# The DMAs that exchange the halves of K and Q are issued by ScalarE on its own queue

## The chip, the cores and the metric

The program runs on all 8 cores of one Trainium2 chip at once, the same program on every core with its own share of the data. The metric is the device time of the slowest core in microseconds. A core has TensorE (PE, matmuls into PSUM banks), VectorE (DVE), ScalarE (ACT), GpSimd (POOL) and SyncE (SP, which here only issues DMAs). Each engine works through its own list in order, and semaphores order the engines among each other.

## What is computed

One transformer layer: layer norm and attention with 32 query heads on 8 key/value heads, weights held as 4-bit codes with a scale per group of 128 channels, rotary position encoding; then layer norm and a gated feed-forward part. Cut to what matters:

```python
# x: (2, 512, 512); HIDDEN 512, NH 32, NKV 8, HD 128, GS 128, FFN 1792
w = (codes - 8) * jnp.repeat(scales, GS, axis=0)          # for q, k, v, o
q, k, v = h @ wq, h @ wk, h @ wv                           # h = layernorm(x)
re = xe * cos - xo * sin; ro = xo * cos + xe * sin          # rope on q and k
attn = softmax(q @ k.T * HD ** -0.5 + causal mask)
x = x + (attn @ v).reshape(b, s, NH * HD) @ wo
nx = layernorm(x); nx = nx * lax.rsqrt(mean(nx ** 2) + 1e-5) * ln_w
x = x + (silu(nx @ gate.T) * (nx @ up.T)) @ down.T
```

## The kernel before

Cores 0 to 3 hold one sequence of the batch, cores 4 to 7 the other. Each core owns a quarter of the 512 tokens as queries (128 of them) and computes K and V for all 512. The attention runs in eight rounds g, one for each key/value head with its four query heads; each engine has a written-out list of steps (SP_STEPS, POOL_STEPS, ACT_STEPS, DVE_STEPS, PE_STEPS), in which step.X@g is step X of round g. Steps of several rounds are interleaved, and an engine never passes a step that waits.

A round takes these steps. SyncE loads the codes of K, Q, V and of the output weights with their scales (load.K, load.Q, load.V, load.O) into codes_in, which has two slots by the parity of g, so a load waits for the conversion of round g - 2. GpSimd converts K and Q (convert, L375), ScalarE V. TensorE projects each of K, Q, V in four blocks of 128 input channels (project.K0 to project.K3, L827 for Q, L831 for K and V), which alternate between two PSUM banks. As each block has its own scale, ScalarE takes block 0 and 2 out of PSUM with the scale into part (scaled, L561 and L564), VectorE adds block 1 and 3 to that into pair (paired, L670 and L674), and add_pairs (L388, GpSimd for K, VectorE for Q and V) adds the two halves into acc. A projection waits until the bank before the last is emptied.

Rope needs the two halves of the 128 partitions of K and Q exchanged. SyncE does this by two DMAs from acc to swapped (swap, L488 and L489), one for each half, after acc is set and rope_sum of the round before has read swapped. Then cosine (L424, acc times the cosine into roped), sine (L399, swapped times the sine) and rope_sum (L431). After that: scores (TensorE, L840), masked with the row minimum (VectorE, L684), exp (ScalarE, L571), recip (VectorE, L691), normed (GpSimd, L410), turn (TensorE transposes, L849), copy_pt (ScalarE, L579), values (L871), copy_o (L594), and out (L879), four a round of two matmuls each, with weights that VectorE dequantizes (weigh, L699, four a round). turn_v and copy_v do the same for V. Behind the last round come the second norm and the feed-forward part in 12 units; each weight unit from the third on is split into a high and a low part (split_hi, split_lo).

SyncE's list holds loads and swaps together; a part of it:

```python
load.V@4 load.V@3 swap.Q@1 load.O@0 load.V@5 swap.K@2 load.K@5 load.Q@4 swap.Q@2 load.O@1 swap.K@3 load_ffn@3
swap.Q@3 load.Q@5 load.O@2 load.K@6 swap.K@4 swap.Q@4 load.Q@6 load.O@3 swap.K@5 load.K@7 load.V@7 swap.Q@5
```

Of the kernel before, what the change touches and what calls it, by code (L numbers as in the profile page):

```python
# [60 lines left out]
def in_order(text):  # L61
# [12 lines left out]
    convert.K@1 convert.K@2 add_pairs.K@0 cosine.K@0 convert.Q@1 sine.K@0 rope_sum.K@0 cosine.Q@0 add_pairs.K@1
    convert.Q@2 cosine.K@1 convert.K@3 cosine.Q@1 sine.K@1 normed.0@0 rope_sum.K@1 normed.1@0 add_pairs.K@2 normed.2@0
    cosine.K@2 convert.Q@3 normed.3@0 cosine.Q@2 normed.0@1 convert.K@4 convert.K@5 sine.K@2 rope_sum.K@2 normed.1@1
    normed.2@1 add_pairs.K@3 cosine.K@3 convert.Q@4 sine.K@3 normed.3@1 normed.0@2 cosine.Q@3 rope_sum.K@3
    add_pairs.K@4 convert.Q@5 normed.1@2 normed.2@2 normed.3@2 cosine.K@4 normed.0@3 cosine.Q@4 normed.1@3
    add_pairs.K@5 convert.K@6 sine.K@4 normed.2@3 rope_sum.K@4 normed.3@3 cosine.K@5 convert.Q@6 sine.K@5 rope_sum.K@5
    normed.0@4 normed.1@4 cosine.Q@5 normed.2@4 add_pairs.K@6 convert.Q@7 convert.K@7 normed.3@4 normed.0@5 normed.1@5  # L80
    cosine.K@6 cosine.Q@6 sine.K@6 rope_sum.K@6 add_pairs.K@7 cosine.K@7 normed.2@5 normed.3@5 cosine.Q@7 normed.0@6
    sine.K@7 rope_sum.K@7 normed.1@6 normed.2@6 normed.3@6 normed.0@7 normed.1@7 normed.2@7 normed.3@7""")
ACT_STEPS = in_order("""
    scaled.K0@0 scaled.K2@0 scaled.Q0@0 scaled.Q2@0 scaled.V0@0 scaled.V2@0 scaled.K0@1 convert.V@1 scaled.K2@1
    convert.V@2 scaled.Q0@1 scaled.Q2@1 scaled.V0@1 scaled.V2@1 exp.0@0 scaled.K0@2 exp.1@0 scaled.K2@2 exp.2@0
    scaled.Q0@2 copy_v@0 convert.V@3 scaled.Q2@2 copy_pt.0@0 scaled.V0@2 copy_pt.1@0 exp.3@0 scaled.V2@2 copy_pt.2@0
    scaled.K0@3 copy_pt.3@0 exp.0@1 scaled.K2@3 scaled.Q0@3 exp.1@1 exp.2@1 scaled.Q2@3 copy_o.1@0 copy_v@1
    copy_pt.0@1 scaled.V0@3 scaled.V2@3 convert.V@4 exp.3@1 scaled.K0@4 scaled.K2@4 copy_pt.1@1 copy_pt.2@1
    scaled.Q0@4 copy_pt.3@1 exp.0@2 exp.1@2 scaled.Q2@4 copy_o.1@1 scaled.V0@4 copy_v@2 exp.2@2 copy_pt.0@2
    scaled.V2@4 exp.3@2 scaled.K0@5 copy_pt.1@2 copy_pt.2@2 scaled.K2@5 copy_pt.3@2 convert.V@5 exp.0@3 scaled.Q0@5  # L90
    exp.1@3 exp.2@3 copy_v@3 scaled.Q2@5 scaled.V0@5 copy_o.1@2 copy_pt.0@3 copy_pt.1@3 scaled.V2@5 exp.3@3
    copy_pt.2@3 scaled.K0@6 exp.0@4 scaled.K2@6 copy_pt.3@3 exp.1@4 exp.2@4 scaled.Q0@6 copy_v@4 scaled.Q2@6
    copy_pt.0@4 copy_o.1@3 convert.V@6 copy_pt.1@4 exp.3@4 exp.0@5 scaled.V0@6 exp.1@5 copy_pt.2@4 scaled.V2@6
    scaled.K0@7 copy_pt.3@4 exp.2@5 scaled.K2@7 scaled.Q0@7 copy_o.1@4 convert.V@7 copy_v@5 scaled.Q2@7 exp.3@5
    copy_pt.0@5 copy_pt.1@5 scaled.V0@7 copy_pt.2@5 exp.0@6 copy_pt.3@5 exp.1@6 exp.2@6 scaled.V2@7 copy_o.1@5
    copy_v@6 copy_pt.0@6 exp.3@6 copy_pt.1@6 copy_pt.2@6 exp.0@7 copy_pt.3@6 exp.1@7 exp.2@7 copy_o.1@6 copy_v@7
    exp.3@7 copy_pt.0@7 copy_pt.1@7 copy_pt.2@7 copy_pt.3@7 copy_o.0@7 copy_o.1@7 table.Sqrt@0 split_hi.4@0 z.hi@0
    y.root@0 table.Silu@0 silu.0@0 silu.1@0 h_hi.0@0 y.keep@0 split_hi.6@0 split_hi.7@0 h_hi.1@0 silu.2@0
    split_hi.10@0 split_hi.11@0 silu.3@0 h_hi.2@0 h_hi.3@0""")
DVE_STEPS = in_order("""  # L100
    paired.K1@0 paired.K3@0 paired.Q1@0 paired.Q3@0 paired.V1@0 paired.V3@0 add_pairs.Q@0 paired.K1@1 add_pairs.V@0
    paired.K3@1 paired.Q1@1 sine.Q@0 paired.Q3@1 rope_sum.Q@0 paired.V1@1 masked.0@0 add_pairs.Q@1 paired.V3@1
    masked.1@0 masked.2@0 paired.K1@2 recip.0@0 recip.1@0 add_pairs.V@1 paired.K3@2 sine.Q@1 paired.Q1@2 recip.2@0
    rope_sum.Q@1 paired.Q3@2 masked.3@0 paired.V1@2 masked.0@1 recip.3@0 weigh.0@0 paired.V3@2 add_pairs.Q@2
    masked.1@1 paired.K1@3 recip.0@1 weigh.1@0 masked.2@1 paired.K3@3 add_pairs.V@2 recip.1@1 weigh.2@0 paired.Q1@3
    sine.Q@2 recip.2@1 paired.Q3@3 add_pairs.Q@3 paired.V1@3 rope_sum.Q@2 masked.3@1 paired.V3@3 weigh.3@0 paired.K1@4
    recip.3@1 weigh.0@1 weigh.1@1 paired.K3@4 weigh.2@1 masked.0@2 masked.1@2 recip.0@2 add_pairs.V@3 paired.Q1@4
    sine.Q@3 recip.1@2 paired.Q3@4 masked.2@2 rope_sum.Q@3 recip.2@2 paired.V1@4 masked.3@2 paired.V3@4 recip.3@2
    add_pairs.Q@4 masked.0@3 masked.1@3 paired.K1@5 weigh.3@1 masked.2@3 add_pairs.V@4 recip.0@3 paired.K3@5 recip.1@3
    weigh.0@2 weigh.1@2 recip.2@3 paired.Q1@5 weigh.2@2 paired.Q3@5 weigh.3@2 masked.3@3 paired.V1@5 sine.Q@4  # L110
    add_pairs.Q@5 rope_sum.Q@4 recip.3@3 paired.V3@5 weigh.0@3 masked.0@4 masked.1@4 paired.K1@6 add_pairs.V@5
    masked.2@4 sine.Q@5 paired.K3@6 recip.0@4 recip.1@4 weigh.1@3 weigh.2@3 recip.2@4 paired.Q1@6 masked.3@4
    rope_sum.Q@5 paired.Q3@6 masked.0@5 recip.3@4 masked.1@5 add_pairs.Q@6 weigh.3@3 recip.0@5 recip.1@5 paired.V1@6
    paired.V3@6 masked.2@5 paired.K1@7 add_pairs.V@6 weigh.0@4 sine.Q@6 paired.K3@7 recip.2@5 rope_sum.Q@6 masked.3@5
    weigh.1@4 paired.Q1@7 paired.Q3@7 weigh.2@4 recip.3@5 masked.0@6 masked.1@6 add_pairs.Q@7 recip.0@6 weigh.3@4
    weigh.0@5 weigh.1@5 recip.1@6 masked.2@6 paired.V1@7 weigh.2@5 recip.2@6 masked.3@6 sine.Q@7 rope_sum.Q@7
    recip.3@6 weigh.3@5 paired.V3@7 masked.0@7 masked.1@7 add_pairs.V@7 weigh.0@6 recip.0@7 masked.2@7 recip.1@7
# [928 lines left out]
```

## Time and profile before

| what | value |
|---|---|
| median of 3 runs (lowest, highest) | 202.9 us (201.55, 205.01) |
| profiled execution: time, span of the slowest core (core 0) | 201.4 us, 199.6 us |
| spans of the eight cores | 192.0 to 199.6 us |
| busy on core 0: PE, DVE, ACT, POOL | 83%, 76%, 52%, 54% of the span |
| TensorE busy on core 0, 120 to 160 us | 39.68 us |
| HBM read | 42.50 MB, 214 GB/s over the span |
| DMAs of L488 and L489, swapped<-acc | 32 of 128 KB |

The start up to some 18 us loads and normalizes x and brings the first codes. The eight rounds follow to about 160 us, then the feed-forward part. A stretch's busy time is what an engine worked in it; the granted clock is a share of TensorE's full speed of 2.4 GHz, so that 0.77 over 10 us is a mean over time at 1.2 and at 2.4 GHz. Idle time in brackets names what ended it.

### The profile page before, as it was taken

The numbers are of one execution on the slowest core, as the hardware profiler recorded it, in microseconds if no ns is written. First come the engines' busy times: TensorE is split into PE (matmuls) and PEld (weight loads), VectorE is DVE, ScalarE is ACT, GpSimd is POOL, SyncE is SP. The second block draws the span as 40 slices with busy tenths as digits, with TensorE's granted clock in tenths as the row PEclk, the third lists the DMA queues.
The fourth block names the chain that finished last, engine by engine and source line by source line (L and its number), as shares of the span: only waits on it lengthen the run. The fifth ranks groups of instructions, "written<-read, shape, count | busy, mean of one in ns | idle before, by whom it ended". The sixth has DMA issues, their size and how long they took to land. (4 is left out here: it accounts for less than half of the span.)

```text
span 199.6 us, 2963 instructions; the slowest of 8 cores (192.0 to 199.6 us)
## 1 busy us (share of the span) xinstructions
...
## 2 busy tenths in 40 slices
...
GB/s 128 258 301 337 162 212 305 250 94 273 306 293 340 158 294 338 383 256 259 298 197 283 378 96 206 335 375 236 251 271 267 311 369 385 190 0 3 0 0 53
DMA packets 11072, 47.15 MB, mean 236 GB/s; under 512 B 1456, under 2 KB 1840, under 8 KB 7088
## 3 DMA queue, kind: packets, MB, share of 16 engines
...
q8 instruction: 7, 0.11, 0.2%
...
HBM read 42.50 MB, written 0.26 MB: 214 GB/s over the span
## 5 line engine op out<-in xcount | busy, mean ns | idle before, releaser
L410 POOL TENSOR_SCALAR probs<-probs,recips 128x128 f32<-128x128 f32 (+3 forms) x32 | 28.5, 897 | 15.4 <-DVE recips L691 15.1
L831 PE MATMUL bank<-xt_hi,codes 128*128 128x512 f16 x64 | 25.9, 405 | 12.1 <-DVE pair L670 5.6
L564 ACT ACTIVATE part<-bank,scales_sb 128x512 f32<-128x512 f32 x32 | 21.9, 684 | 25.9 <-PE bank L831 25.6
L375 POOL TENSOR_SCALAR codes<-codes_in 128x512 f16<-128x512 int32 (+1 forms) x17 | 22.5, 1323 | 19.7 <-DMA codes_in<-qkv_codes 15.2
L879 PE MATMUL bank<-o_weights,o_sb 128*128 128x512 f32 x64 | 30.7, 594 | 0.0
L699 DVE SCALAR_TENSOR_TENSOR o_weights<-codes_in,o_scales_sb 128x512 f32<-128x512 int32 x32 | 26.9, 856 | 4.0 <-issue 3.3
L674 DVE SCALAR_TENSOR_TENSOR pair<-bank,scales_sb,part 128x512 f32<-128x512 f32 x32 | 23.8, 743 | 5.7 <-PE bank L831 5.2
L831 PE MATMUL bank<-xt_lo,codes 128*128 128x512 f16 x64 | 25.9, 405 | 0.0
L571 ACT ACTIVATE probs<-probs,lowest 128x128 f32<-128x128 f32 (+3 forms) x32 | 17.9, 563 | 10.9 <-DVE lowest L684 10.8
L840 PE MATMUL bank<-roped 128*128 128x128 f32 (+3 forms) x64 | 21.9, 450 | 0.0
L561 ACT ACTIVATE part<-bank,scales_sb 128x128 f32<-128x128 f32 x64 | 18.2, 375 | 5.9 <-PE bank L827 5.8
L831 PEld LDWEIGHTS bank<-xt_hi,codes 128*128 128x128 f16 x64 | 6.5, 101 | 28.4 <-DVE pair L670 8.9
L684 DVE CUSTOM_DVE_ANT_0 probs<-bank,mask_sb 128x128 f32<-128x128 f32 (+3 forms) x32 | 15.4, 483 | 6.3 <-PE bank L840 5.0
L827 PE MATMUL bank<-xt_hi,codes 128*128 128x128 f16 x128 | 17.0, 221 | 3.5 <-DVE pair L674 1.7
L670 DVE SCALAR_TENSOR_TENSOR pair<-bank,scales_sb,part 128x128 f32<-128x128 f32 x64 | 17.8, 339 | 2.8 <-ACT part L561 1.8
L871 PE MATMUL bank<-pt,v_sb 128*128 128x128 f32 (+3 forms) x70 | 18.9, 414 | 0.0
L579 ACT ACTIVATE pt<-bank 128x128 f32<-128x128 f32 (+3 forms) x32 | 13.7, 438 | 9.5 <-PE bank L849 9.5
L849 PE MATMUL bank<-ident,probs 128*128 128x128 f32 x80 | 13.9, 280 | 4.0 <-POOL probs L410 3.9
L827 PEld LDWEIGHTS bank<-xt_hi,codes 128*128 128x128 f16 x128 | 12.4, 98 | 9.6 <-DVE pair L670 3.8
L827 PE MATMUL bank<-xt_lo,codes 128*128 128x128 f16 x128 | 16.9, 220 | 0.0
L871 PEld LDWEIGHTS bank<-pt,v_sb 128*128 128x128 f32 x70 | 12.1, 190 | 6.0 <-issue 3.3
L879 PEld LDWEIGHTS bank<-o_weights,o_sb 128*128 128x128 f32 x64 | 11.3, 190 | 7.5 <-issue 5.5
...
## 6 DMA issues: line engine op xcount, KB each, us to landing
...
```

The costliest lines, as they stand in the source:

```text
L375: last = ops.tensor_scalar(dst, src, -8.0, 1.0, ALU.add, ALU.mult)
L410: last = ops.tensor_scalar(p, p, by, 1.0, ALU.mult, ALU.mult)
L561: last = nc.scalar.activation(head_of(dst, h), head_of(src[:], h), ACT.Identity, scale=by)
L564: last = nc.scalar.activation(dst, src[:], ACT.Identity, scale=by)
L571: nc.scalar.activation(p, p, ACT.Exp, bias=lowest[:, nn:nn + 1], scale=-1.0, accum_out=sums[:, nn:nn + 1]).then_inc(p_exp, 1)
L674: last = nc.vector.scalar_tensor_tensor(out=dst, in0=src[:], scalar=by, in1=even, op0=ALU.mult, op1=ALU.add)
L699: nc.vector.scalar_tensor_tensor(out=o_weights[:, g % 2, n], in0=codes_in[:, g % 2, O_AT + n * HID:O_AT + (n + 1) * HID], scalar=-8.0, in1 ...
L827: last = nc.tensor.matmul(to, wq[:, h, kb], own, start=xx is xt_hi, stop=xx is xt_lo)
L831: last = nc.tensor.matmul(dst[:], wk[:, kb], xx[:, kb], start=xx is xt_hi, stop=xx is xt_lo)
L840: nc.tensor.matmul(s_bank[nn % 2][:, 0:seen(n)], roped[:, g % 2, Q, n * P:(n + 1) * P], roped[:, g % 2, K, 0:seen(n)], start=True, stop=Tr ...
L871: last = nc.tensor.matmul(to[:, u:end], v_sb[:, t], pt[:, t, u:end], start=t == 0, stop=t == end - 1)
L879: nc.tensor.matmul(y_bank[:], o_sb[:, g % 2, n * OWN:(n + 1) * OWN], o_weights[:, g % 2, n], start=False, stop=nn == NH - 1).then_inc(out_ ...
```

## The change

The steps swap.K@g and swap.Q@g leave SyncE's list and stand in ScalarE's, where the two DMAs are issued on ScalarE's queue with the same waits (acc of this round, rope_sum of the round before). Loads, converts and all others stay on their engines. Part (two buffers) and pair (four) become one part of six: a half sum is scaled into its buffer by ScalarE and summed in place by VectorE (summed takes the place of paired), and a buffer is free again once acc of its K, Q or V of the round before is set. CHAINED is empty, so every sum still is of two blocks. The five lists are written anew. The core of the diff:

```diff
-SM_BUFS, PAIR_BUFS, UNIT_BUFS = 3, 4, 3
+SM_BUFS, SUM_BUFS, UNIT_BUFS = 3, 6, 3
...
 SP_STEPS = in_order("""
-    load.K@2 load.V@1 load.Q@1 load_own@0 load.K@4 load.K@3 swap.K@0 load.V@2 load.Q@2 swap.Q@0 load.Q@3 swap.K@1
...
+    load.K@2 load.Q@1 load.V@1 load.O@0 load.Q@2 load.V@2 load.V@3 load.K@3 load_own@0 load.Q@4 load.Q@3 load.V@4
...
 ACT_STEPS = in_order("""
...
+    exp.2@2 scaled.V0@4 copy_o.1@1 copy_v@2 scaled.V2@4 copy_pt.0@2 swap.K@4 exp.3@2 convert.V@5 swap.Q@4 copy_pt.1@2
+    scaled.K0@5 copy_pt.2@2 scaled.K2@5 exp.0@3 scaled.Q0@5 scaled.Q2@5 copy_pt.3@2 exp.1@3 exp.2@3 copy_v@3
...
 DVE_STEPS = in_order("""
...
-    weigh.1@6 recip.2@7 split_hi.3@0 weigh.2@6 masked.3@7 recip.3@7 weigh.3@6 split_hi.2@0 weigh.0@7 weigh.1@7
-    weigh.2@7 split_lo.2@0 weigh.3@7 y.stats@0 y.center@0 split_lo.3@0 z.lo@0 y.var@0 y.rstd@0 gated.0@0 split_lo.4@0
...
+    masked.1@7 weigh.2@5 weigh.3@5 masked.2@7 summed.V3@7 add_pairs.V@7 recip.0@7 recip.1@7 recip.2@7 masked.3@7
+    weigh.0@6 weigh.1@6 weigh.2@6 weigh.3@6 recip.3@7 weigh.0@7 split_hi.2@0 weigh.1@7 weigh.2@7 weigh.3@7
+    split_lo.4@0 y.stats@0 y.center@0 split_hi.3@0 y.var@0 z.lo@0 split_lo.3@0 split_lo.2@0 y.rstd@0 gated.0@0
...
 PE_STEPS = in_order("""
...
+    scores.0@7 scores.1@7 turn.1@6 turn.2@6 out.0@5 scores.2@7 turn.3@6 out.1@5 project.V3@7 values.1@6 scores.3@7
+    turn.0@7 out.2@5 turn_v@7 out.3@5 out.0@6 turn.1@7 turn.2@7 out.1@6 turn.3@7 values.0@7 values.1@7 out.2@6 out.3@6
...
-            ops.tensor_tensor(acc[:, w], pair[:, 2 * u % PAIR_BUFS], pair[:, (2 * u + 1) % PAIR_BUFS],
+            ops.tensor_tensor(acc[:, w], part[:, first % SUM_BUFS], part[:, second % SUM_BUFS],
...
-            def swap(g, w):
-                sp.wait_ge(acc_set[w], g + 1)
-
-                after(sp, rope_set[w], g)
-                sp.dma_start(swapped[0:HALF, w], acc[HALF:HD, w]).then_inc(swap_done[w], 16)
-                sp.dma_start(swapped[HALF:HD, w], acc[0:HALF, w]).then_inc(swap_done[w], 16)
...
-                after(act, pj_paired, i // 2 - 1)
-                src, dst = product_bank(i), part[:, i // 2 % 2]
+                r = RUN_AT[g, w, kb]
+                run_free(act, r)
+                src, dst = product_bank(i), part[:, r % SUM_BUFS]
...
+            def swap(g, w):
+                act.wait_ge(acc_set[w], g + 1)
+
+                after(act, rope_set[w], g)
+                act.dma_start(swapped[0:HALF, w], acc[HALF:HD, w]).then_inc(swap_done[w], 16)
+                act.dma_start(swapped[HALF:HD, w], acc[0:HALF, w]).then_inc(swap_done[w], 16)
...
-            def paired(g, w, kb):
+            def summed(g, w, kb):
```

What stands where in the built programs is shown at three places. The first is SyncE's list at load.Q@5 (the load of 128x2048 of qkv_codes). Before, the swaps of K and Q of round 3 stand ahead of it, with a pair of feed-forward loads between them:

```order
L488 DMA swapped<-acc 64x512
L489 DMA swapped<-acc 64x512
L493 DMA gate<-gate_w 128x2048
L493 DMA up<-up_w 128x2048
L488 DMA swapped<-acc 64x512
L489 DMA swapped<-acc 64x512
L480 DMA codes_in<-qkv_codes 128x2048
```

Now, with load.K@4, load.O@2 (codes and scales), then load.K@6, load.K@5 and load.V@5 ahead of it:

```order
L511 DMA codes_in<-qkv_codes 128x512
L511 DMA codes_in<-o_codes 128x2048
L513 DMA o_scales_sb<-o_scales 128x2048
L511 DMA codes_in<-qkv_codes 128x512 x3
L511 DMA codes_in<-qkv_codes 128x2048 x2
```

load.Q@5 stands behind loads alone. The second place is VectorE's list in round 1, from paired.Q1@1 (four instructions, one a head) on; the sine of Q (swapped<-swapped,rope_q_sb) stood between the sums of block 1 and block 3:

```order
L670 SCALAR_TENSOR_TENSOR pair<-bank,scales_sb,part 128x4x32 x4
L399 TENSOR_TENSOR swapped<-swapped,rope_q_sb 128x512
L670 SCALAR_TENSOR_TENSOR pair<-bank,scales_sb,part 128x4x32 x4
L431 TENSOR_TENSOR roped<-roped,swapped 128x512
L674 SCALAR_TENSOR_TENSOR pair<-bank,scales_sb,part 128x512
```

Now, from summed.Q1@1 on; o_weights is weigh.0@0, acc is add_pairs.Q@1:

```order
L704 SCALAR_TENSOR_TENSOR part<-bank,scales_sb,part 128x4x32 x4
L733 SCALAR_TENSOR_TENSOR o_weights<-codes_in,o_scales_sb 128x512
L704 SCALAR_TENSOR_TENSOR part<-bank,scales_sb,part 128x4x32 x4
L419 TENSOR_TENSOR acc<-part 128x512
L430 TENSOR_TENSOR swapped<-swapped,rope_q_sb 128x512
L708 SCALAR_TENSOR_TENSOR part<-bank,scales_sb,part 128x512
```

The sine of Q moved behind the sum of block 3 and add_pairs.Q@1, and weigh.0@0 moved ahead of that sum. The third place is ScalarE's list in rounds 0 and 1, from scaled.Q@0 (two blocks of four heads) on, before:

```order
L561 ACTIVATE part<-bank,scales_sb 128x4x32 x8
L564 ACTIVATE part<-bank,scales_sb 128x512 x3
L373 ACTIVATE codes<-codes_in 128x512
L564 ACTIVATE part<-bank,scales_sb 128x512
L373 ACTIVATE codes<-codes_in 128x512
L561 ACTIVATE part<-bank,scales_sb 128x4x32 x8
```

And now, with the swaps of K and Q of round 0 and of K of round 1:

```order
L583 ACTIVATE part<-bank,scales_sb 128x4x32 x8
L586 ACTIVATE part<-bank,scales_sb 128x512
L614 DMA swapped<-acc 64x512
L615 DMA swapped<-acc 64x512
L586 ACTIVATE part<-bank,scales_sb 128x512 x3
L614 DMA swapped<-acc 64x512
L615 DMA swapped<-acc 64x512
L396 ACTIVATE codes<-codes_in 128x512
L583 ACTIVATE part<-bank,scales_sb 128x4x32 x8
L614 DMA swapped<-acc 64x512
L615 DMA swapped<-acc 64x512
```

Swap.K@0 moved between scaled.V0@0 and scaled.V2@0, swap.Q@0 between scaled.K2@1 and convert.V@1, and swap.K@1 behind the sums of Q of round 1.

## Rows read from the trace of the kernel before

**Rows 1.** Cores: span, mean granted clock of each

```profile
core 4: 192.0 us, clock 0.998
core 5: 197.2 us, clock 0.997
```

**Rows 2.** Stretches, core 0: length, PE, PEld, DVE, ACT, POOL busy, clock, DMA, GB/s

```profile
10.00:22.00 12.00, 8.02 (x38) 5.01 (x39) 6.69 (x14) 4.51 (x10) 4.98 (x6) 1.00 0.89 297
22.00:30.00 8.00, 6.51 (x50) 2.72 (x47) 6.37 (x14) 6.13 (x16) 7.31 (x6) 1.00 0.90 231
30.00:40.00 10.00, 5.77 (x36) 3.37 (x34) 6.00 (x14) 3.86 (x9) 6.84 (x5) 0.77 0.80 238
40.00:50.00 10.00, 9.25 (x57) 4.82 (x56) 8.43 (x22) 7.69 (x22) 8.44 (x8) 0.89 0.80 214
...
60.00:120.00 60.00, 53.48 (x301) 31.09 (x300) 49.51 (x120) 36.58 (x97) 47.54 (x42) 1.00 0.85 275
```

**Rows 3.** The same view of core 4, from 60 to 120 us

```profile
60.00:120.00 60.00, 56.77 (x320) 33.64 (x320) 53.77 (x120) 37.98 (x100) 50.26 (x42) 1.00 0.86 290
```

**Rows 4.** SyncE's queue, its waits: line, releaser, us in total, times, longest us

```profile
SPq L160 <- POOL roped L431: 22.4, 5, 8.9
SPq L488 <- DVE acc L388: 21.0, 6, 4.8
SPq L160 <- DVE roped L431: 12.0, 3, 9.1
SPq L488 <- POOL acc L388: 11.0, 6, 3.6
```

**Rows 5.** Timelines: start, duration, engine, line; GpSimd's convert.Q@3, SyncE's load.Q@5

```profile
50.55 1.90 POOL L375 TENSOR_SCALAR codes<-codes_in 128x2048 f16<-128x2048 int32 x1
...
69.37 0.61 SPq L480 DMA_DIRECT2D codes_in<-qkv_codes  x1
```

**Rows 6.** The chain that ended last: start us, us, what

```profile
69.37 12.16 DMA codes_in<-qkv_codes
```

**Rows 7.** Timeline of GpSimd: convert.K@1 and convert.Q@5, [idle before <- releaser]

```profile
18.35 0.62 POOL L375 TENSOR_SCALAR codes<-codes_in 128x512 f16<-128x512 int32 x1 [3.21 <-DMA codes_in<-qkv_codes]
...
81.61 1.90 POOL L375 TENSOR_SCALAR codes<-codes_in 128x2048 f16<-128x2048 int32 x1 [2.88 <-DMA codes_in<-qkv_codes]
```

**Rows 8.** Tile swapped: its DMA issues, ns min/median/max, and landing

```profile
L488 SPq DMA_DIRECT2D swapped<-acc x16: 461/467/543, 22.8 to 134.6; - x16
L489 SPq DMA_DIRECT2D swapped<-acc x16: 467/597/1786, 23.4 to 135.2; - x16
...
DMA to landing us min/median/max: 2.2/3.8/10.7
```

**Rows 9.** Timeline of VectorE: paired.Q1@1, sine.Q@0, and a later sine of Q

```profile
30.60 1.12 DVE L670 SCALAR_TENSOR_TENSOR pair<-bank,scales_sb,part 128x128 f32<-128x128 f32 x4 [1.09 <-ACT part L561]
33.88 1.56 DVE L399 TENSOR_TENSOR swapped<-swapped,rope_q_sb 128x512 f32<-128x512 f32 x1 [2.16 <-DMA swapped<-acc]
...
107.69 0.95 DVE L399 TENSOR_TENSOR swapped<-swapped,rope_q_sb 128x512 f32<-128x512 f32 x1 [2.28 <-DMA swapped<-acc]
```

**Rows 10.** Timeline of TensorE: project.V1@1 on core 0, then on core 4

```profile
36.53 0.61 PE L831 MATMUL bank<-xt_hi,codes 128*128 128x512 f16 x1 [3.26 <-DVE pair L670]
...
35.95 0.39 PE L831 MATMUL bank<-xt_hi,codes 128*128 128x512 f16 x1 [3.03 <-DVE pair L670]
```

**Rows 11.** ScalarE's waits, the one for the double buffer of part

```profile
ACT part L564 <- DVE pair L670: 0.3, 1, 0.3
```

**Rows 12.** Timelines at the attention's end: weigh, normed.3@7, the last five outs, split_lo.2

```profile
148.57 0.68 DVE L699 SCALAR_TENSOR_TENSOR o_weights<-codes_in,o_scales_sb 128x512 f32<-128x512 int32 x1
...
151.01 2.15 POOL L410 TENSOR_SCALAR probs<-probs,recips 128x512 f32<-128x512 f32 x1 [1.38 <-DVE recips L691]
...
156.20 4.46 PE L879 MATMUL bank<-o_weights,o_sb 128*128 128x512 f32 x10
...
156.26 2.28 DVE L448 TENSOR_TENSOR w_lo<-gate,w_hi 128x2048 fp32r<-128x2048 f32 x1
```

More of the change, by code:

```diff
@@ L73 @@
-POOL_STEPS = in_order("""
[L74 to L82, printed above, removed]
@@ L83 @@
-ACT_STEPS = in_order("""
[L84 to L99, printed above, removed]
@@ L100 @@
-DVE_STEPS = in_order("""
[L101 to L117, printed above, removed]
-    weigh.1@6 recip.2@7 split_hi.3@0 weigh.2@6 masked.3@7 recip.3@7 weigh.3@6 split_hi.2@0 weigh.0@7 weigh.1@7
-    weigh.2@7 split_lo.2@0 weigh.3@7 y.stats@0 y.center@0 split_lo.3@0 z.lo@0 y.var@0 y.rstd@0 gated.0@0 split_lo.4@0
-    split_hi.5@0 split_lo.5@0 h_lo.0@0 gated.1@0 split_lo.6@0 h_lo.1@0 split_lo.7@0 gated.2@0 split_hi.8@0
-    split_lo.8@0 split_hi.9@0 split_lo.9@0 split_lo.10@0 gated.3@0 h_lo.2@0 split_lo.11@0 h_lo.3@0 result@0""")
@@ L144 @@
-    values.0@7 values.1@7 out.3@6 out.0@7 out.1@7 out.2@7 out.3@7 z.turn@0 unit.0@0 unit.1@0 unit.2@0 turn_h.0@0
-    unit.3@0 unit.4@0 turn_h.1@0 unit.5@0 unit.6@0 unit.7@0 unit.8@0 turn_h.2@0 unit.9@0 turn_h.3@0 unit.10@0
-    unit.11@0""")
+    project.Q0@1 project.Q1@1 project.Q2@1 project.Q3@1 project.V0@1 project.V1@1 turn_v@0 project.V2@1 project.V3@1
+    project.K0@2 scores.0@0 scores.1@0 project.K1@2 project.K2@2 project.K3@2 scores.2@0 project.Q0@2 project.Q1@2
+    project.Q2@2 scores.3@0 project.Q3@2 turn.0@0 project.V0@2 project.V1@2 project.V2@2 scores.0@1 turn.1@0 own@0
@@ new lines @@
+    project.V3@2 scores.1@1 project.K0@3 project.K1@3 project.K2@3 turn.2@0 project.K3@3 project.Q0@3 scores.2@1
+    turn_v@1 turn.3@0 project.Q1@3 project.Q2@3 values.1@0 project.Q3@3 turn.0@1 scores.3@1 project.V0@3 out.0@0
+    project.V1@3 project.V2@3 out.1@0 project.V3@3 project.K0@4 scores.0@2 turn.1@1 turn.2@1 scores.1@2 project.K1@4
+    project.K2@4 turn.3@1 project.K3@4 project.Q0@4 scores.2@2 turn_v@2 project.Q1@4 project.Q2@4 values.1@1
+    project.Q3@4 project.V0@4 turn.0@2 scores.3@2 out.2@0 project.V1@4 project.V2@4 out.3@0 turn.1@2 scores.0@3
@@ new lines @@
+    project.V3@4 project.K0@5 scores.1@3 turn.2@2 project.K1@5 project.K2@5 turn_v@3 project.K3@5 project.Q0@5
+    scores.2@3 project.Q1@5 turn.3@2 project.Q2@5 out.0@1 project.Q3@5 scores.3@3 turn.0@3 project.V0@5 values.1@2
+    project.V1@5 out.1@1 turn.1@3 scores.0@4 scores.1@4 project.V2@5 scores.2@4 turn.2@3 project.V3@5 project.K0@6
+    out.2@1 out.3@1 project.K1@6 project.K2@6 turn.3@3 turn_v@4 project.K3@6 project.Q0@6 values.1@3 scores.3@4
+    project.Q1@6 out.0@2 turn.0@4 project.Q2@6 out.1@2 project.Q3@6 out.2@2 turn.1@4 turn.2@4 project.V0@6
```

152 lines of the change are left out of this document (105 added, 47 removed).

## The prediction

> **What bounds the kernel now.** I read the cores first, then busy time by stretch, then SyncE's own waits, then the timelines at the places where TensorE idles, and last the chain that ended last. The spans of the eight cores run from 192.0 us (core 4) [rows 1] to 199.6 (core 0), although all do the same work; the time is that of the slowest. From 120 to 160 us TensorE of core 0 is busy 39.68 us (the table above), so nothing is to be had there. Between 60 and 120 us it is busy 53.48 of 60.00 us on core 0 [rows 2] and 56.77 on core 4 [rows 3]: the slow core loses 3.3 us more in the same stretch. Before that, in 30 to 50 us, core 0 idles and also runs at a granted clock of 0.77 and 0.89 [rows 2].
>
> Where does it idle? SyncE's queue issues loads and swaps in one order, and a swap has to wait for its inputs. SyncE waited 21.0 and 11.0 us for acc, 22.4 and 12.0 us for roped [rows 4], 66.4 us in which no load behind could be issued. Two things follow.
> - A load that is ready is issued late. load.Q@5 needs only the slot freed by convert.Q@3, over at 50.55 + 1.90 = 52.45 us, but stands behind swap.K@3 and swap.Q@3 and is issued at 69.37 [rows 5]. It takes 12.16 us and lies in the chain that ended last [rows 6]; GpSimd idles 2.88 us for it before 81.61 [rows 7].
> - A swap stands behind the loads. Its landing takes 2.2 us at the least, 3.8 in the median and 10.7 at most [rows 8]. VectorE idles for swapped three times, first 2.16 us before 33.88, last 2.28 us before 107.69 [rows 9]. The first costs most: paired.Q3@1 stands behind that sine of Q, and TensorE, which needs its bank for project.V1@1, idles 3.26 us before 36.53; core 4 idles 3.03 at the same place [rows 10].
>
> **The change part by part.** Each term is in us of the slowest core; the sum is made on the profiled run (span 199.6, 201.4 in all).
>
> *A, the stall at 33 us.* The swap of Q no longer stands behind four loads, and sine.Q@0 now comes after summed.Q3@1. That takes away up to 3.3. In its place weigh.0@0 now stands ahead of summed.Q3@1 and needs the first output-projection load. The code block of K@1, for which GpSimd waited until 18.35 us [rows 7], ends 3.64 MB of SyncE's queue by the tile sizes; 3.74 MB more end with that load. At 297 GB/s, the rate from 10 to 22 us [rows 2], they take 12.6 us, so it lands at 30.9; VectorE comes there at 30.60 + 1.12 = 31.7 [rows 9]. At 231 GB/s, the rate from 22 to 30 us [rows 2], it is 2.8 us late. As SyncE's queue now stays full I take the former, and 0.4 for the risk. ScalarE also issues four swaps in these rounds. An issue pair costs SyncE 0.467 + 0.597 = 1.06 us [rows 8]; what it costs ScalarE no row shows. Below, nothing, since ScalarE is busy only 6.13 + 3.86 = 10.0 of 18 us from 22 to 40 [rows 2]; above, 4 x 1.06 = 4.3, as the projections hand two banks back and forth here. I take 1.2. A: -3.3 + 0.4 + 1.2 = -1.7 (from -3.3 to +3.8).
>
> *B, the clock.* Core 0 loses (1 - 0.77) x 10 + (1 - 0.89) x 10 = 3.4 us to the granted clock; its matmuls are stretched to 0.61 us right behind the 3.26 us gap, while core 4 shows 0.39 behind its 3.03 us gap [rows 10]. So the gap does not always bring it. With the gap smaller the fall should be rarer. But core 5, at a clock of 0.997, still ends at 197.2 [rows 1], so no more than 2.4 can come of it. I take -2.0 (from -2.4 to 0).
>
> *C, loads and swaps from 60 to 120 us.* Without swaps in its queue SyncE issues load.Q@5 as soon as the conversions ahead allow, some 10 us earlier. The 2.88 us on GpSimd and VectorE's two later waits for swapped go or shrink. What TensorE can get back is what core 4 does better here, 3.3 [rows 2, 3]. I take -2.9 (from -3.3 to 0).
>
> At the landing of a swap a rule can be weighed. The row gives 2.2 to 10.7 us behind loads [rows 8]. The Trainium skill, "DMA: Bandwidth & Descriptors", section "Queues, rings and completion order", says that each DMA engine takes turns between the queue rows that have work, a packet at a time. By it a swap on ScalarE's row lands near 2.2 us even under a full load queue, and C would be its whole 3.3; by the median row it lands at 3.8 and the sines still wait a little. No run here shows two rows at work yet.
>
> *D, issues on ScalarE in the steady rounds.* 12 swaps x 1.06 = 12.7 us of issuing from round 2 on, if all of it lay on the path; nothing, if all fell into ScalarE's idle time, which from 60 to 120 us is 60 - 36.58 = 23.4 us [rows 2]. Queued behind a swap on ScalarE are scaled (frees a bank for TensorE), exp and copy_pt (feed turn and values). For instance in round 4, swap.K@4 and swap.Q@4 both stand between scaled.V2@4 and scaled.K0@5, for which TensorE's project.K2@5 waits. Seven or eight swaps fall into those 60 us, so the idle time is about three times the issues (8 x 1.06 = 8.5), and I stay near the lower end: +1.0.
>
> *E, the end of the attention.* In VectorE's order recip.3@7 now stands behind four weighs; before it came straight behind masked.3@7. A weigh there takes 0.68 us, the normed.3 that follows 2.15 on GpSimd [rows 12]. With masked.3 about as long as a weigh, that is 5 x 0.68 + 2.15 = 5.6 us from the end of scores.3@7 to turn.3@7. TensorE has four outs in between (two matmuls each, ten of them in 4.46 us [rows 12], so 0.89 an out) and ten 128x128 transposes, estimated at a quarter of such a matmul each: 4 x 0.89 + 10 x 0.11 = 4.7. So +0.9 (from 0, where GpSimd's span is rough, to all four weighs, 2.7). I take +0.8.
>
> *At nothing.* The six shared buffers in place of two and four: ScalarE waited for VectorE's pair only 0.3 us [rows 11], and the sums keep their operation and shape; without that cover it would be this 0.3. In the feed-forward part split_lo.4 goes ahead of the second norm, where VectorE waits for the last outs, and split_hi.3 behind it, where it waits for the first units; if that cover is gone it costs a split, 2.28 us [rows 12].
>
> Sum: -1.7 - 2.0 - 2.9 + 1.0 + 0.8 = -4.8, so 196.6 for the profiled run. That run lies 1.5 under the median of 202.9 of the three runs; against the median it is **198.1 us**.
>
> **The rivals.**
> 1. *The gain without the price.* ScalarE's issues vanish in its idle time and the loads are in time: -3.3 - 2.4 - 3.3 = -9.0, so 194. For it: core 4 at 192.0 shows what the same program takes without the late loads [rows 1]. Against it: the price terms of A, D and E all have a place.
> 2. *Only the queue changes, not the landing.* The loads that now run ahead keep the DMA engines full (0.85 of them were busy from 60 to 120 us already [rows 2]), the swaps land no sooner, and the sines go on holding VectorE. Then A and B give nothing, C half, and D and E remain: -1.5 + 1.0 + 0.8 = +0.3, so 203. The Trainium skill, same page, section "Issuing engines are not separate DMA queues", speaks for this: issuing from several engines "will only save the time on the sequencer it takes to initiate the DMA". Against it: SyncE's 66.4 us are waits, not issues [rows 4], and sine.Q@0 itself has moved.
> 3. *Slower: ScalarE blocks.* ScalarE stops at swap.K until rope_sum.K of the round before is done, and everything behind it waits, as SyncE's loads did. SyncE's waits for roped alone were 34.4 us [rows 4]. It decides when the price passes the gross gain of 8.2 (3.3 + 2.0 + 2.9) and 4.1 more: 12.3 us, or 0.77 us of delay for each of 16 swaps that reaches TensorE. That is 0.7 of an issue pair. With 14 of the 16 pairs on the path, 14.8, the time is 202.9 - 8.2 + 14.8 = 209.5. Against it: in the new order each swap stands behind steps that need about as long as its inputs, and ScalarE's idle time is large.
>
> **How the numbers follow.** Forecast, 195.5 to 200.5: 0.45. Rival 1, 192 to 195.5: 0.18. Rival 2, 200.5 to 206: 0.20. Rival 3, above 206: 0.17. Two per cent, about what a measurement of this kernel can tell from no change, is 198.8 and 207.0. Of the forecast's 0.45, 0.30 lie under 198.8. Faster 0.48, within 0.35, slower 0.17. The range 193.0 to 205.5 leaves out most of rival 3 and the low end of rival 1, under 2 in 10; the forecast's own range is 195.5 to 200.5.
>
> **What would show it.** A: the gap of 3.26 us before project.V1@1 is gone and weigh.0@0 shows no wait for a DMA. B: granted clock at 1.00 from 30 to 50 us on the cores that fell. C: SyncE waits for conversions only, GpSimd no longer for codes after the start, swaps land in under 3.8 us, and the slow cores' TensorE is busy about 56.5 of 60 us. D: ScalarE's issue pairs near 1.06 us, no TensorE wait for part over 1 us. E: a gap of about 1 us before the last turn. I am wrong if TensorE's waits for part or pair grow by more than 5 us in the steady rounds (rival 3), or if VectorE still idles 2 us for swapped (rival 2).

## The result, and the profile after

The changed kernel takes 218.53 us (median of 4 runs, 217.98 to 219.66), the kernel before 203.47 (201.55 to 205.01). The ratio is 1.078, 95% interval 1.068 to 1.088: slower by 15.1 us, where 198.1 was forecast. Times here and below are medians over all executions of a kernel, while ratios and intervals leave out those in a second, slower state in which a die shows a lower clock. All eight cores have become slower, and their clocks lie between 0.952 and 0.968. The cores, the slowest and the fastest (compare [rows 1]):

```profile
core 2: 216.8 us, clock 0.960
core 3: 210.8 us, clock 0.968
```

The stretches of core 2, with the columns of [rows 2]:

```profile
30.00:40.00 10.00, 3.81 (x37) 2.23 (x35) 6.48 (x14) 3.41 (x10) 6.35 (x6) 0.96 0.64 175
40.00:50.00 10.00, 8.14 (x36) 3.58 (x36) 7.14 (x15) 5.53 (x13) 4.34 (x4) 0.70 0.70 163
60.00:120.00 60.00, 53.27 (x312) 31.74 (x313) 45.57 (x114) 35.72 (x99) 47.11 (x41) 0.97 0.85 262
120.00:160.00 40.00, 32.20 (x149) 18.64 (x148) 22.89 (x60) 17.84 (x50) 22.42 (x21) 0.96 0.57 184
```

Against core 0 before, TensorE is busy 15.02 - 11.95 = 3.1 us less from 30 to 50, 53.48 - 53.27 = 0.2 less from 60 to 120, and 39.68 - 32.20 = 7.5 less from 120 to 160, where it had hardly idled. The clock took 0.4 + 3.0 + 60 x 0.03 + 40 x 0.04 = 6.8 us in these stretches against 3.4 before. That is 10.8 + 3.4 = 14.2 of the 17.2 us by which the span grew: 3.1 from 30 to 50 us, where the clock took 3.4 us both times, 0.2 + 1.8 from 60 to 120, and 7.5 + 1.6 from 120 to 160. So the loss lies at the two ends of the rounds, the larger part at the last. Tile swapped, as [rows 8]:

```profile
L614 ACTq DMA_DIRECT2D swapped<-acc x16: 468/468/500, 24.3 to 147.4; - x16
L615 ACTq DMA_DIRECT2D swapped<-acc x16: 606/620/1554, 24.9 to 147.9; - x16
...
DMA to landing us min/median/max: 2.2/5.4/11.2
```

The swaps land later, not sooner: 5.4 us in the median against 3.8. Who waits, by the waits of VectorE, GpSimd, ScalarE and SyncE (total us, times, longest):

```profile
DVE swapped L430 <- DMA swapped<-acc: 15.0, 4, 6.0
...
POOL swapped L430 <- DMA swapped<-acc: 11.2, 2, 7.7
...
POOL acc L419 <- DMA swapped<-acc: 4.6, 2, 3.5
...
ACT part L586 <- issue: 6.5, 2, 5.7
...
SPq L511 <- DVE o_weights L733: 72.6, 6, 18.5
...
SPq L511 <- POOL codes L398: 38.3, 6, 11.2
SPq L511 <- ACT codes L396: 20.3, 2, 14.0
```

VectorE and GpSimd waited 7.7 us for swapped before and wait 30.8 us for swaps now. Until the end of the attention SyncE waits for conversions and for weigh (o_weights) only. The first stall, from the timelines of ScalarE, GpSimd and TensorE on core 2:

```profile
24.33 0.50 ACTq L614 DMA_DIRECT2D swapped<-acc  x1
...
33.67 1.26 POOL L419 TENSOR_TENSOR acc<-part 128x512 f32<-128x512 f32 x1 [3.51 <-DMA swapped<-acc]
...
36.31 1.52 POOL L462 TENSOR_TENSOR roped<-roped,swapped 128x512 f32<-128x512 f32 x1
...
37.91 0.47 ACTq L614 DMA_DIRECT2D swapped<-acc  x1
38.41 0.62 ACTq L615 DMA_DIRECT2D swapped<-acc  x1
39.14 0.69 ACT L586 ACTIVATE part<-bank,scales_sb 128x512 f32<-128x512 f32 x1 [5.70 <-issue]
...
39.88 0.61 PE L871 MATMUL bank<-xt_hi,codes 128*128 128x512 f16 x1 [4.11 <-ACT part L586]
```

swap.K@0 is issued at 24.33; add_pairs.K@1 may not overwrite acc before it has landed, at 33.67. rope_sum.K@0 follows at 36.31, and only then can ScalarE issue swap.K@1, at 37.91. The scaled behind it starts after 5.70 us of idle time and TensorE idles 4.11 us; its matmuls then take 0.61 us, the longer of the two durations in [rows 10]. The later stalls are direct: a sine of Q on VectorE, and a sine of Q and one of K at 133 and 138 us, from the timelines; and, in the chain that ended last (start, us, what), swap.K@7:

```profile
70.72 0.69 DVE L430 TENSOR_TENSOR swapped<-swapped,rope_q_sb 128x512 f32<-128x512 f32 x1 [6.01 <-DMA swapped<-acc]
...
133.47 0.69 DVE L430 TENSOR_TENSOR swapped<-swapped,rope_q_sb 128x512 f32<-128x512 f32 x1 [5.80 <-DMA swapped<-acc]
...
137.91 1.61 POOL L430 TENSOR_TENSOR swapped<-swapped,rope_k_sb 128x512 f32<-128x512 f32 x1 [7.67 <-DMA swapped<-acc]
```

```profile
143.44 8.78 DMA swapped<-acc
```

What happens in between is in the trace's DMA records, each of which is one row of a transfer (2 KB for a swap, up to 8 KB for a load of codes) or a completion. A swap has 160 of them. For four of the 16 swaps: us from the issue to the first and last record, and the load records that ran between these two.

```
core 2, changed kernel            first   last   load records beside, mean bytes
issue  37.91 (no load queued)      1.13   2.55      0
issue  59.91                       4.68  10.24    205   6994
issue 122.16                       5.00  10.29    199   7410
issue 126.11                       6.27  11.16    196   7524
```

A swap alone is through in 2.55 us. In the three beside queued loads the first row comes 3.5 to 5 us later, and then some 200 / 16 = 12 load records run on each DMA engine while the swap's rows get through. A swap issued just ahead of the loads starts at once: that of 69.56 us, 0.6 us before five loads, has its first row after 1.13 us and its last after 4.34, with 209 load records of 1.9 KB in between.

### The profile page after: what moved, and what is told of

It reads as the page before. It is cut to its first block and busy times, and to the rows that moved or that the text cites. A ratio compares the mean times of both kernels' runs of the same rounds, so it can differ in the third digit from the quotient of the medians.

```text
span 216.8 us, 2959 instructions; the slowest of 8 cores (210.8 to 216.8 us)
## 1 busy us (share of the span) xinstructions
PE 172.4 (79%) x860; PEld 102.1 (47%) x860; DVE 148.5 (69%) x317; ACT 102.9 (47%) x250; POOL 103.8 (48%) x97
## 5 line engine op out<-in xcount | busy, mean ns | idle before, releaser
L871 PE MATMUL bank<-xt_hi,codes 128*128 128x512 f16 x64 | 27.2, 425 | 18.5 <-DVE part L704 6.7
L441 POOL TENSOR_SCALAR probs<-probs,recips 128x128 f32<-128x128 f32 (+3 forms) x32 | 25.7, 808 | 27.9 <-DVE recips L725 27.5
L708 DVE SCALAR_TENSOR_TENSOR part<-bank,scales_sb,part 128x512 f32<-128x512 f32 x32 | 23.9, 748 | 14.7 <-PE bank L871 8.8
L919 PE MATMUL bank<-o_weights,o_sb 128*128 128x512 f32 x64 | 33.4, 628 | 0.0
L880 PE MATMUL bank<-roped 128*128 128x128 f32 (+3 forms) x64 | 23.2, 458 | 3.6 <-POOL roped L462 3.6
L733 DVE SCALAR_TENSOR_TENSOR o_weights<-codes_in,o_scales_sb 128x512 f32<-128x512 int32 x32 | 24.3, 778 | 2.4 <-issue 2.4
L583 ACT ACTIVATE part<-bank,scales_sb 128x128 f32<-128x128 f32 x64 | 18.1, 369 | 11.5 <-PE bank L867 11.2
L704 DVE SCALAR_TENSOR_TENSOR part<-bank,scales_sb,part 128x128 f32<-128x128 f32 x64 | 17.8, 341 | 4.2 <-ACT part L583 2.1
L867 PEld LDWEIGHTS bank<-xt_hi,codes 128*128 128x128 f16 x128 | 12.7, 100 | 12.6 <-DVE part L708 4.3
L430 DVE TENSOR_TENSOR swapped<-swapped,rope_q_sb 128x512 f32<-128x512 f32 x8 | 8.2, 1026 | 15.0 <-DMA swapped<-acc 15.0
L430 POOL TENSOR_TENSOR swapped<-swapped,rope_k_sb 128x512 f32<-128x512 f32 x8 | 11.8, 1480 | 11.2 <-DMA swapped<-acc 11.2
L419 POOL TENSOR_TENSOR acc<-part 128x512 f32<-128x512 f32 x8 | 11.0, 1378 | 9.4 <-DVE part L708 4.7
## 6 DMA issues: line engine op xcount, KB each, us to landing
codes_in<-qkv_codes SPq DMA_DIRECT2D x8, 1024.0 KB, 10.3
```

Source lines behind the costliest of these rows:

```text
L430: ops.tensor_tensor(half, half, table, ALU.mult).then_inc(sin_set[w], 1)
L441: last = ops.tensor_scalar(p, p, by, 1.0, ALU.mult, ALU.mult)
L708: last = nc.vector.scalar_tensor_tensor(out=dst, in0=src[:], scalar=by, in1=so_far, op0=ALU.mult, op1=ALU.add)
L733: nc.vector.scalar_tensor_tensor(out=o_weights[:, g % 2, n], in0=codes_in[:, g % 2, O_AT + n * HID:O_AT + (n + 1) * HID], scalar=-8.0, in1 ...
L867: last = nc.tensor.matmul(to, wq[:, h, kb], own, start=xx is xt_hi, stop=xx is xt_lo)
L871: last = nc.tensor.matmul(dst[:], wk[:, kb], xx[:, kb], start=xx is xt_hi, stop=xx is xt_lo)
```

## The experiments

Theory 1: loads that run ahead, or that stood behind the swap in the one queue, now run beside it and make it late. Theory 2: ScalarE stops in order at a swap. Theory 3: the new lists are slow of themselves. Ratios are to the kernel before; brackets hold the 95% interval.

**ScalarE's part alone.** The kernel before; ScalarE's list gets a swap's two waits at 16 places, then two DMA issues besides.

```diff
+            def blocked(g, w):
+                act.wait_ge(acc_set[w], g + 1)
+                after(act, rope_set[w], g)
+                for i in (4 * g + 2 * (w == Q), 4 * g + 2 * (w == Q) + 1):          # second kernel only
+                    act.dma_start(idle[0:1, i:i + 1], mask_dram[0:1, 0:1]).then_inc(idled, 16)
```

> The kernel before, all DMAs where they were; ScalarE's list alone gets, at the 16 places where the swaps stood when they were moved with the old lists (233.8 us), the two waits of a swap (acc set, rope_sum of the round before) and issues nothing. This is the price of the in-order stop alone. Theory 1 (traffic): 202 to 206, as before. Theory 2 (the stop): 215 to 235.

> The kernel before with its swaps on SyncE, and at the 16 places in ScalarE's list the two waits of a swap (204.5 us with the waits alone) followed by two DMA issues that carry 4 bytes each into a tile nobody reads. This is the price of stopping and issuing on ScalarE without the swap's traffic and landing. Theory 1 (traffic and landing are the cost): 203 to 208. Theory 2 (ScalarE's issues, 16 x 1.09 = 17.4 us, on the path): 214 to 222.

Waits alone: 204.46 us, ratio 1.002 [0.995, 1.009]; in this kernel the stop costs nothing that can be measured. With the issues: 207.47, 1.017 [1.009, 1.025], 3.4 us. The expectation took these for whole issues; the tile view of that run shows that they are not:

```profile
L597 ACTq DMA_DIRECT2D idle<-mask x32: 208/236/499, 23.3 to 135.6; - x32
```

An empty issue takes 0.236 us, a pair 0.47, a swap's pair 0.468 + 0.620 = 1.09. So 3.4 us is read as a lower bound for the issues; in proportion it would be 7.8, an estimate. Part of the 3.4 may be the swaps' own landing, 4.5 us in the median of that run against 3.8.

**The lists and the queue apart.** The old lists with the swaps on ScalarE: SyncE free; SyncE held where its swaps stood, by the swap's waits; SyncE held there until the swap has landed. And the new lists with the swaps on SyncE, and the changed kernel with SyncE held until landings.

```diff
 SP_STEPS   -swap.K@0 ... -swap.Q@7       (first)   swap.X@g -> hold.X@g   (second, third)
+            def hold(g, w):
+                sp.wait_ge(acc_set[w], g + 1)              # second
+                after(sp, rope_set[w], g)                  # second
+                sp.wait_ge(swap_done[w], 32 * (g + 1))     # third, alone
```

> The kernel before with its lists and its part and pair buffers as they were; the 16 swaps alone are moved from SyncE's list into ScalarE's, each at the step that ScalarE reached when SyncE issued it in the trace of before. SyncE's loads no longer stand behind swaps. Theory 1 (loads that run ahead make the swaps land late): 208 to 218, landing above 5 us. Theory 2 (ScalarE's order): 208 to 218 as well, with ScalarE idle at swaps by 5 us and more. Theory 3 (the new lists): 201 to 206, like before.

> As the kernel before with the swaps moved to ScalarE, but SyncE still waits for acc and rope_sum where its swaps stood, so no load is issued sooner than it was: only the issuing engine and its queue differ from the kernel before. Theory 1 (the loads that run ahead): 201 to 206, landing 4 us or less. Theory 2 (ScalarE's order and its 1.1 us per pair): 207 to 216, since the swaps stand in ScalarE's list all the same. Theory 3 (the new lists): 201 to 206.

> The kernel before with its swaps on ScalarE at the same places (233.8 us free, 235.4 with SyncE held until acc and rope_sum), but now SyncE waits where each swap stood until that swap has landed, so no load that stood behind a swap runs beside it. Theory 1 (loads running beside the swap): median landing 3.8 us or less, 204 to 215. Theory 2 (ScalarE's stop): 228 to 238, landing short all the same.

> The changed kernel with its new lists and its six shared sum buffers, but the swaps issued by SyncE again: each swap stands in SyncE's list where ScalarE issued it in the changed kernel's trace (swap.K@0 behind load.V@2, and so on). Medians to compare: 203.5 us before, 218.5 changed. Theory 1 (loads that run ahead of the swaps keep the DMA engines full, the swaps land late): the swaps now hold the loads back as before, so 203 to 208, and the median landing goes back under 4.5 us from 5.4. Theory 2 (ScalarE stops in order at a swap): its idle time before a scaled of 5.7 us goes, 203 to 207. Theory 3 (the new lists themselves are slow, the queue has no part): it stays at 214 or more.

> The changed kernel, swaps on ScalarE, but SyncE waits for a swap's landing at the places where ScalarE issued it in the changed kernel's trace, and in the first round load.O@0 waits for swap.K@0, load.Q@2 for swap.Q@0. Theory 1 (traffic): landing 4 us or less against 5.4, 205 to 214. Theory 2 (ScalarE's stop): 214 to 224, landing shorter and time the same or longer, since the loads come later.

Landings (min, median, max) of the second and the third, and VectorE's wait in the second:

```profile
DMA to landing us min/median/max: 2.2/7.7/11.8
```

```profile
DVE swapped L400 <- DMA swapped<-acc: 23.8, 6, 5.8
```

```profile
DMA to landing us min/median/max: 2.2/4.4/10.4
```

Free: 233.78, 1.147 [1.137, 1.157], landing 6.7, slower than any of the theories had it. Held by the waits: 235.38, 1.150 [1.137, 1.163], although no load passes the waits that held it before, and the stop is free: the loads that stood behind the swap are now issued beside it, and the median landing doubles from 3.8 to 7.7. Theory 1, as first put (loads that run ahead), expected 201 to 206 here and is wrong in that half; theory 2 (207 to 216) and theory 3 (201 to 206) miss it too. Held until the landing: 219.48, 1.072 [1.058, 1.087], landing 4.4; 16 us come back when those loads are kept off. What remains there is not settled by it, since SyncE now waits out every landing and the loads come late. The new lists with the swaps on SyncE: 229.6, 1.126 [1.118, 1.134], where theories 1 and 2 expected 203 to 208 and theory 3 had 214 or more; but the landing is 7.0, as the swaps stand behind loads at the places taken, so the run cannot tell slow lists from late swaps. The changed kernel held: 224.28, 1.094 [1.080, 1.107], landing 6.5; SyncE holds only what it issues later, so loads issued shortly ahead of a swap still ran beside it (230 load records beside the swap of 82.31 us, 182 beside that of 131.85), and weigh waited 6.6 us for scales that came late. Neither theory foresaw that landing.

**Little load traffic.** From round 2 on the loads of codes and output scales move an eighth of their columns, so these kernels do not compute the layer; then two feed-forward loads are also kept behind swap.Q@3 and swap.Q@4. Each with the kernel before as control, and with the old lists and swaps on ScalarE.

```diff
-                sp.dma_start(codes_in[:, g % 2, at], src).then_inc(code_in[w][g % 2], 16)
+                dst, few = codes_in[:, g % 2, at], slice(0, (at.stop - at.start) // (8 if g > 1 else 1))
+                sp.dma_start(dst[:, few], src[:, few]).then_inc(code_in[w][g % 2], 16)
 SP_STEPS   +hold.Q@3 load_ffn@3 ... +hold.Q@4 load_ffn@2      (thin_ffn; behind the swaps themselves in before)
```

> The changed kernel, but from round 2 on each load of codes and of output scales moves only an eighth of its columns; the rest stays as the rounds before left it, so the output is not the reference's. The loads of rounds 0 and 1 and the feed-forward weights are whole. Theory 1 (the loads' traffic makes the swaps late): 196 to 204, swaps landing near 2.2 us once round 2 begins, VectorE's and GpSimd's waits for swapped after 50 us under 2 us in all. Theory 2 (ScalarE stops in order whatever the DMAs do): 210 or more. Theory 3 (the new lists): 210 or more.

> The control for the run with thin loads: the kernel before, with an eighth of the columns in each load of codes and output scales from round 2 on, so its output is not the reference's. The changed kernel with the same cut took 209.95 us. Theory 1 (load traffic that runs beside the swaps is the larger part of the loss): 199 to 204, so that the distance of changed to before falls from 15 to 10 us or less. Theory 2 (ScalarE stops in order at a swap, whatever the DMAs do): 193 to 197, the distance stays near 15.

> The changed kernel with thin loads (209.95 us), and the two feed-forward loads that ran beside swaps now wait: load_ffn@3 until swap.Q@3 has landed, load_ffn@2 until swap.Q@4 has. The output is not the reference's, as an eighth of the columns is loaded from round 2 on. Theory 1 (late landing beside loads is the cost): median landing 2.2 to 2.5 us, no wait for swapped over 3 us after 50 us, 201 to 205. Theory 3 (the new lists cost about 10 us of themselves): 207 to 211.

> Control: the kernel before with thin loads (199.2 us) and the same two feed-forward loads put behind swap.Q@3 and swap.Q@4 in SyncE's list; the output is not the reference's. Both theories: 196 to 200.

> The kernel before with its swaps on ScalarE, SyncE waiting for each swap's landing (219.5 us, median landing 4.4), now with thin loads and the feed-forward loads behind swap.Q@3 and swap.Q@4; the output is not the reference's. No load runs beside a swap after 50 us and none is late. What is left against before_thin_ffn is ScalarE's issues and the landing alone. Theory 1: 200 to 205 (the 3.4 us of the issues). Theory 2 (ScalarE's part is larger than the run with empty issues showed): 209 or more.

| kernel | thin loads | and feed-forward loads away from swaps |
|---|---|---|
| before | 0.975 [0.964, 0.986] | 0.972 [0.965, 0.979] |
| changed | 1.031 [1.023, 1.039] | 0.996 [0.991, 1.001] |
| old lists, swaps on ScalarE, held until landing | | 0.999 [0.995, 1.004] |

Landing in the changed kernel with both cuts; no engine waits for a swap over 0.4 us:

```profile
DMA to landing us min/median/max: 2.2/2.5/6.4
```

The distance of changed to before falls from 7.8% to 5.6% and then to 2.4% (0.996 - 0.972, 4.9 us): some 10 of the 15 us are there only when whole loads run beside swaps. With thin loads alone, theory 1's 196 to 204 us was missed (209.95): the swaps at 113.61 and 117.86 us still took 9.96 and 9.14 us to their last record, beside rows of 8 KB, which only the feed-forward loads still have there. Theory 3 (207 to 211 us) falls. The last row is at 2.8%, or 5.6 us, with the old lists and landings of 2.3 us in the median. What both kernels still have over the control is that ScalarE issues the swaps and stops for them, and the distance lies between 3.4 and the estimate of 7.8. This is by elimination, as no run takes issues and stops away, and it does not part the two. In the changed kernel with both cuts ScalarE idles behind swaps, which it never does in the control:

```profile
ACT probs L599 <- issue: 5.9, 3, 2.8
ACT part L592 <- issue: 2.1, 1, 2.1
```

**Rows of 2 KB.** Each load with rows of 8 KB is issued as four DMAs.

```diff
+            def pieces(dst, src, count, arrived):
+                n = src.shape[-1] // count
+                for c in range(0, n * count, n):
+                    sp.dma_start(dst[:, c:c + n], src[:, c:c + n]).then_inc(arrived, 16)
```

> The changed kernel, but every load with rows of 8 KB (codes of Q and of the output weights, their scales, the feed-forward weights) is issued as four DMAs of a quarter of the columns, so the same bytes move in rows of 2 KB, the size of a swap's rows. In the changed kernel's trace a swap alone has its first packet 1.1 us after its issue and its last 2.6 us after; beside loads of 8 KB packets the first comes 4 to 6 us and the last 8 to 11 us after. Theory 1a (the DMA engines take turns by packet, and those ahead are counted in packets, so that large load packets make a small swap slow): median landing 2.5 to 4 us against 5.4, time 205 to 212. Theory 1b (what counts is the bytes of loads in flight): landing and time as before the split, 5.4 us and 216 to 221.

> The same split of the loads in the kernel before with its swaps on ScalarE and SyncE held until acc and rope_sum (235.4 us, median landing 7.7). Theory 1a (turns by packet): landing 3 to 4.5 us, time 207 to 217. Theory 1b (bytes): 230 or more.

> Control: the same split of the loads in the kernel before, whose swaps stand in the loads' own queue. Both theories: within 3 us of 203.5, since in one queue a swap has to wait for the loads ahead whatever their rows; landing stays near 3.8 us. If it loses or gains more, the split has a price or a gain of its own, to be taken off the two others.

The control loses, where no change over 3 us was expected: 1.038 [1.028, 1.048], 7.7 us, so the split has a price of its own. The changed kernel: 220.76, 1.081 [1.071, 1.090], landing 6.4 in the median and 8.8 at most, against 5.4 and 11.2. The old lists held by the waits: 219.09, 1.077 [1.067, 1.087] against 1.150, landing

```profile
DMA to landing us min/median/max: 3.0/6.1/8.3
```

The longest landings fall in both, the median falls in one (7.7 to 6.1) and rises in the other, and the shortest do not fall, so theory 1a holds in half. Against the control the two are at 4.3% and 3.9%, in place of 7.8% and 15.0%: if the split costs the same in all three, which no run shows, long load rows are a good part of the loss. Beside a swap there are now up to 587 load records of 1.8 KB to its 160, in place of some 200 of 7.4 KB, so a swap's rows do not alternate one by one with those of the loads. Whether the DMA engines take long turns or the swap's rows reach them late, these runs do not tell.

**ScalarE's wait for rope_sum, and two feed-forward loads.** Two buffers for swapped; then, with whole loads, the holds of thin_ffn in the changed kernel; and in the kernel before swap.Q@3 ahead of load_ffn@3.

```diff
-                after(act, rope_set[w], g)
+                after(act, rope_set[w], g - 1)
 ...
-    ... swap.K@3 load_ffn@3 swap.Q@3 load.Q@5 ...
+    ... swap.K@3 swap.Q@3 load_ffn@3 load.Q@5 ...
```

> The changed kernel with two buffers for swapped, by the parity of the round, so that a swap on ScalarE waits for acc and for the rope_sum of two rounds before, which is long done. ScalarE's stop of 5.7 us at swap.K@1 goes. Theory 1 (late landing): 214 to 219, since the sines still wait for the same landing and VectorE's wait for swapped stays above 10 us. Theory 2 (the stop for rope_sum, which late landings make long, is the path): 206 to 211.

> The changed kernel with whole loads; load_ffn@3 waits until swap.Q@3 has landed and load_ffn@2 until swap.Q@4 has, nothing else differs (the run thin_ffn without the thin loads). If late landings at 120 to 160 us, beside feed-forward loads, are a good part of the loss: 210 to 215, and VectorE's and GpSimd's waits for swapped after 120 us under 5 us against 13 in the changed kernel. If the loads of codes do the same there: 216 to 221.

> The kernel before with two neighbours in SyncE's list exchanged: swap.Q@3 now stands ahead of load_ffn@3 (2 MB) instead of behind it. The swap lands about 6 us sooner. If VectorE's sine of Q and TensorE's scores of round 3 are on the path: 201 to 202.5. If round 3 has slack there, or load.Q@5, which comes no sooner, bounds it: 203 to 204.

Two buffers: 217.39, 1.070 [1.063, 1.077], the same as the changed kernel within the intervals; the sines wait for the same landings. ScalarE's stop did not go as expected, since swap.K@1 still waits for acc, and add_pairs.K@1 for the landing of swap.K@0:

```profile
33.95 1.26 POOL L423 TENSOR_TENSOR acc<-part 128x512 f32<-128x512 f32 x1 [4.66 <-DMA swapped<-acc]
...
36.47 0.69 ACT L590 ACTIVATE part<-bank,scales_sb 128x512 f32<-128x512 f32 x1 [3.99 <-issue]
```

The holds: 222.67, 1.098 [1.092, 1.104], slower than the changed kernel and above both ranges: the two swaps at 87.6 and 89.4 us now met them and the loads behind and took 10.3 and 12.6 us. The exchange in the kernel before: 205.25, 1.015 [1.010, 1.020], a little slower, where a gain or nothing was expected. In its slowest core TensorE is busy 16.50 of 20 us from 80 to 100 at a clock of 0.83; that core before had 18.57 at 1.00. Which load makes it late was not followed up. No version here beats the kernel before.

## Why the prediction was wrong

The step that failed is the landing of a swap on a queue of its own, which C took as 2.2 to 3.8 us and A as no longer in the way. Beside the loads it took 5.4 in the median and up to 11.2, and the engines behind it stood still with it.

- **A, the first stall (-1.7).** Wrong, and the step that failed is the first: "The swap of Q no longer stands behind four loads, and sine.Q@0 now comes after summed.Q3@1. That takes away up to 3.3." In the list this is so, and sine.Q@0 ran at 36.63 without a wait. But on the DMA engines the swaps still meet the loads, and A had no term for swap.K@0: issued at 24.33, it kept add_pairs.K@1 waiting until 33.67 and ScalarE behind it. The gap of 3.26 us became 4.11 by way of that landing. The 0.4 for weigh.0@0 was not needed: it ran at 32.73 with no wait for a DMA.
- **B, the clock (-2.0).** Wrong. As the gap stayed, the clock took the same 3.4 us from 30 to 50 us (0.96 and 0.70 in place of 0.77 and 0.89), and 3.4 more from 60 to 160, where the kernel before lost none.
- **C, loads and swaps (-2.9).** Wrong twice, and TensorE of the slowest core was busy 53.27 us from 60 to 120, not 56.5. The landing grew from 3.8 to 5.4 us. And load.Q@5 was not issued "some 10 us earlier": it stands behind load.K@6, which waits for convert.K@4, and came with its neighbours at 70.20, after 69.37 before. The timelines of SyncE and, for convert.K@4, GpSimd:

```profile
58.54 0.45 SPq L513 DMA_DIRECT2D o_scales_sb<-o_scales  x1
...
69.56 0.62 POOL L398 TENSOR_SCALAR codes<-codes_in 128x512 f16<-128x512 int32 x1
...
70.20 2.35 SPq L511 DMA_DIRECT2D codes_in<-qkv_codes  x5
```

- **The rule weighed there.** By "a packet at a time" the swap was taken to land near 2.2 us. The records show a late first row and then some 200 load records among the swap's 160. The Trainium skill, "DMA: Bandwidth & Descriptors", section "Queues, rings and completion order", calls a packet a run of typically some 9 to 17 descriptors that an engine drains before it turns to another queue row; the prediction took the turn as too short to matter. The first row's 3.5 to 5 us and the 587 short load records beside a split run's swap fit turns of many rows; the 200 to 160 alone would fit turns of one. How long a turn is was not tested.
- **D, ScalarE's issues (+1.0, and 1.2 in A).** The duration was right, 0.468 + 0.620 = 1.09 us a pair; the price was not, as far as it can be told by elimination: 4.9 and 5.6 us remain where landings are short, in place of 2.2, and stops are in them, for which the sum had no term.
- **E, the end (+0.8).** There was no gap: normed.3@7 did wait for recip.3@7 behind the four weighs, but took 0.69 us, not 2.15, and TensorE had outs until the last turn, which follows without idle time:

```profile
167.68 0.69 POOL L441 TENSOR_SCALAR probs<-probs,recips 128x512 f32<-128x512 f32 x1 [3.45 <-DVE recips L725]
...
168.49 0.60 PE L889 MATMUL bank<-ident,probs 128*128 128x128 f32 x4
```

- **The rivals.** Rival 2 had the mechanism, with 0.20, but its worst case was "no sooner", so its price was 0.3 us; that a swap can land later on a queue of its own was not weighed. The section of the Trainium skill that it cited, "Issuing engines are not separate DMA queues", also says that DMAs of different engines run on the same 16 DMA engines and interleave. The trace agrees, with some 200 load records among a swap's. Rival 3's time (209.5) was nearer than its mechanism: ScalarE did stop for 5.7 us, but behind a late landing, and the stop alone cost nothing measurable in act_waits. No case was priced near 218.5.

In sum some 10 us of the loss come from loads beside the swaps, by late landings, and some 5 us, by elimination, from ScalarE's issues and stops. The split rests on the controls and on the effects adding up; the interval of the second part is about 2 us either way.
